# A fused GNN and masked-attention kernel: VectorE's loop over the middle attention chunks written out

### What is the reference?

```python
h = jnp.maximum(_layernorm(x, axis=-1), 0.0)
x = x + _L0_gnn_ref(h, adj, adj, W1, b1, W2, b2)   # mean of 16 picked neighbours, then a two-layer MLP
h = jnp.maximum(_layernorm(x, axis=-1), 0.0)
# _L1_gnn_ref:
q, k, v = h @ Wq.T, h @ Wk.T, h @ Wv.T
scores = jnp.where(adj.T, q @ k.T, -1e30)          # 4096 x 4096
attn = jnp.where(adj.T, jax.nn.softmax(scores, axis=1), 0.0)
x = x + attn @ v
```

### Which lines change?

On VectorE alone, the loop over chunks 1 to 5 becomes five copies of its body in a row. The chunk number is a Python integer in them, so the waits compare semaphores with constants, and there is no branch between the chunks. The loops of ScalarE, TensorE and GpSimd stay, and so do the order and the number of VectorE's arithmetic instructions.

```diff
         running_max(0, KT - 1)
         maxima(0)
         chunk(0, first=True)
-        with dve.Fori(1, NC - 2) as c:
+        for c in range(1, NC - 2):
             chunk(c)
         chunk(NC - 2, more2=False)
         chunk(NC - 1, more=False, more2=False)
```

### What did one profiled run look like?

How to read it: one execution, slowest core, us unless ns; L and a number is a source line. 1 busy time by engine, 2 the same in 40 slices (tenths; PEclk the granted TensorE clock), 3 DMA queues, 4 the chain that set the end, 5 groups by cost and what they waited for, 6 DMA issues and landing times.

```text
span 1167.2 us, 19855 instructions
## 1 busy us (share of the span) xinstructions
PE 1087.1 (93%) x7201; PEld 733.0 (63%) x7201; DVE 908.3 (78%) x1522; ACT 502.7 (43%) x735; POOL 382.6 (33%) x315
## 2 busy tenths in 40 slices
PE   0489999999999999899999999999999999999988
PEld 0377687877455554466666666756756756666677
DVE  8889999999990128887787687697687787787786
ACT  1801312222123122265465365375365465455475
POOL 0201340213202100054254254254344344434344
PEclk9999999999999999999999999999999999999999
DMA  9445444564440101111020020020020020020010
GB/s 212 140 113 141 111 124 127 130 160 105 130 109 1 54 27 38 37 45 28 19 64 29 20 61 20 19 63 27 19 63 27 18 64 18 27 64 28 1 38 19
DMA packets 77153, 74.12 MB, mean 63 GB/s; under 512 B 4881, under 2 KB 71698, under 8 KB 77074
## 3 DMA queue, kind: packets, MB, share of 16 engines
q1 hardware_dynamic: 77074, 73.16, 23.4%
HBM read 47.98 MB, written 8.39 MB: 48 GB/s over the span
## 4 chain that ended last, share of the span: by engine, by line
PE 72%; DVE 14%; issue 7%; ACT 3%; POOL 2%; DMA 1%; SPq 1%; DVEq 0%; ACTq 0%; POOLq 0%
PE banks L1257 22%; PE banks L732 13%; PE banks L1290 8%; PE banks L1294 8%; PE banks L1292 8%; PE banks L746 4%; PE banks L753 4%; DVE small L459 3%; DVE banks L1056 2%; PE banks L802 2%; PE banks L1241 1%; DVE big L1043 1%; POOL rows_a L394 1%; ACT small L1187 1%; DVE adj_pair L1031 1%
## 5 line engine op out<-in xcount | busy, mean ns | idle before, releaser
L997 POOL TENSOR_TENSOR small<-small 128x512 f16<-128x512 f32 x246 | 289.4, 1177 | 410.2 <-ACT small L1195 410.2
L1257 PE MATMUL banks<-small,h2t 128*128 128x512 f16 x1536 | 366.2, 379 | 11.0 <-DVE big L1043 9.0
L1187 ACT ACTIVATE small<-small,exp_bias,exp_scale 128x512 f32<-128x512 f32 x256 | 206.5, 810 | 261.6 <-DVE small L1082 261.6
L732 PE MATMUL banks<-big 128*128 128x256 fp8e3 (+1 forms) x1664 | 240.1, 303 | 47.4 <-DVE big L488 46.3
L1290 PE MATMUL banks<-v_hi,small 128*128 128x257 f16 x1016 | 278.2, 274 | 3.6 <-POOL small L997 2.1
L1294 PE MATMUL banks<-v_hi,small 128*128 128x257 f16 x1016 | 278.1, 274 | 0.0
L1292 PE MATMUL banks<-v_lo,small 128*128 128x256 f16 x1016 | 277.7, 273 | 0.0
L1043 DVE SCALAR_TENSOR_TENSOR big<-adj_pair,banks 128x512 f32<-128x512 uint8 x256 | 175.5, 686 | 115.1 <-PE banks L1257 112.8
L1257 PEld LDWEIGHTS banks<-small,h2t 128*128 128x128 f16 x1536 | 148.4, 98 | 155.9 <-DVE big L1043 18.6
L732 PEld LDWEIGHTS banks<-big 128*128 128x128 f16 x1664 | 160.1, 97 | 122.4 <-issue 48.4
L1082 DVE TENSOR_TENSOR small<-big,banks 128x512 f32<-128x512 f32 x256 | 171.9, 680 | 20.8 <-issue 13.7
(11 more groups left out here) (127 smaller groups left out, 701.6 us busy)
## 6 DMA issues: line engine op xcount, KB each, us to landing
adj_pair<-in_adj SPq DMA_DIRECT2D x64, 256.0 KB, 2.9
adj_pair<-in_adj SPq DMA_DIRECT2D x22, 512.0 KB, 3.7
small<-adj_pair SPq DMA_DIRECT2D x88, 128.0 KB, 3.5
small<-in_adj SPq DMA_DIRECT2D x10, 512.0 KB, 4.4
small<-small SPq DMA_DIRECT2D x40, 128.0 KB, 3.5
h2t<-in_x SPq DMA_DIRECT2D x8, 512.0 KB, 14.3
rows_a<-in_x SPq DMA_DIRECT2D x8, 512.0 KB, 5.2
x_scratch<-rows_b SPq DMA_DIRECT2D x8, 512.0 KB, 4.1
```

The source lines that it names most:

```text
L732: last = nc.tensor.matmul(res_ps[c % 2][:, h, q], h_j[:, k, s, h * P:(h + 1) * P], chosen, start=(k == 0 and s == 0), stop=(k == KT - 1 an ...
L997: nc.gpsimd.tensor_tensor(p_lo[:, slot, :], p_32[:, slot, :], p_hi[:, slot, :], ALU.subtract)\
L1187: nc.scalar.activation(p_32[:, slot, :], p_32[:, slot, :], ACT.Exp, bias=exp_bias[:, :], scale=exp_scale[:, :])\
L1257: last = nc.tensor.matmul(qk_ps[turn(k) % QK_RING], h2t[:, h, s, k * P:(k + 1) * P], t_q[:, h, u, :], start=(n == 0), stop=(n == 5))
```

### What were the times without the change?

| what | value |
|---|---|
| median of 3 runs | 1169.64 us (1169.43 to 1170.06) |
| the profiled execution: its own time | 1169.03 us |
| its span | 1167.2 us |
| TensorE (PE) busy | 1087.1 us, 93% |
| VectorE (DVE) busy | 908.3 us, 78% |
| ScalarE (ACT) busy | 502.7 us, 43% |
| GpSimd (POOL) busy | 382.6 us, 33% |
| mean granted TensorE clock | 0.997 |
| chain that ended last, by engine | PE 72%, DVE 14%, issue 7%, ACT 3% |

### What was predicted before the run?

Inside attention TensorE was taken to set the pace, except at chunk turns, where VectorE's jump back made it run dry. Four turns at 1.54 us gave 6.2 us, less a little: 1163.7 us, range 1162.3 to 1166.3.

### What happened to the run time?

New time over old: 0.9931, so faster.

| | before | after |
|---|---|---|
| median of 6 runs | 1169.85 us (1169.43 to 1172.05) | 1162.02 us (1161.03 to 1162.68) |
| profiled execution: its own time, its span | 1169.03, 1167.2 us | 1161.91, 1160.0 us |
| TensorE busy | 1087.1 us, 93% | 1085.5 us, 94% |
| VectorE busy | 908.3 us, 78% | 906.9 us, 78% |
| chain that ended last | PE 72%, DVE 14%, issue 7% | PE 75%, DVE 14%, issue 5% |

The ratio after to before is 0.9931, 95% interval 0.9918 to 0.9943: between 6.7 and 9.6 us less, 7.8 by the medians. The spans of the two profiled executions differ by 7.2 us.

A forecast was written before the change was run, and what follows sets the result against it.

The forecast's parts named there:

- the yardstick for written-out code: Loop's chunk 1, entered without a jump: first shift 0.20 us after the spread ends, 89.01 us from spread to spread.
- the 6.2 us of its sum: At four turns between chunks, VectorE starting 1.54 us sooner, all of it showing in chunk length: 4 x 1.54 = 6.2 us.
- The reserve of 0.2 us: A little taken off the 6.2 us, since some delay may return in the crowded first microseconds of the chunk.
- The way to the other side: Fetching five straight bodies stalls VectorE 3.4 us per chunk and again mid chunk: about 1175 us; chance of slower 0.04.
- The other engines' loops: TensorE's and ScalarE's loops jump back at these turns too; nothing new expected there, no TensorE jump showing between spread and scores.

### Why was the prediction right in direction and cause, and too small?

**The main cause.** A jump back over a chunk's code at the end of VectorE's loop made VectorE stand still for 3.4 to 3.6 us at each of four turns between chunks. It would have waited 1.7 us there in any case, for the maximum that TensorE spreads; the rest made it late, the masked score banks came free later, and TensorE ran dry. Written out, VectorE has no such stall, and TensorE's idle time behind `mask` in the five chunks fell from 10.5 to 3.5 us; the span fell by 7.2 us. With a body of two chunks, so one jump instead of four, one chunk in five was long, 90.35 us against 88.80, and the kernel took 1163.66 us, where the written-out one took 1162.02. With 3.64 us of idle work on VectorE in place of a jump the chunks behind it took 90.4 us, and with 1.27 us of it they stayed at 88.8; that kernel took 1165.23 us.

**The step that failed: the yardstick for written-out code.** The prediction took the loop's own first chunk, which is entered without a jump, for what a chunk without the loop would do: a first shift 0.20 us after the spread of the maximum ends, and 89.01 us for the chunk. On the jumps it was right. The four chunks behind them had been 90.55, 90.48, 90.49 and 90.68 us, and what these lie above 89.01, 1.54 + 1.47 + 1.48 + 1.67 = 6.16 us, agrees with the 6.2 us of its sum, which had taken the first of them four times. But the first chunk was a loop body too, with wait counts worked out in registers. Written out, its first shift starts 0.03 us after the spread, and it takes 88.81 us. The sum put this term at nothing; it is about 0.2 us in each of five chunks, 1.04 us together: 6.16 + 1.04 = 7.20 us, the whole difference of the spans.

In chunk 1 the term was measured without any jump; behind the jumps it is what is left when the 6.16 us are taken off. Register counts alone explain about half of it: in the kernel with a body of two chunks, a chunk with register counts that follows another chunk inside the body took 88.91 us, 0.11 us more than written out, and the chunk with which the loop starts took 89.03 us. What the other 0.1 us at a loop's start is was not found. The kernel before already showed a sign of the term. Ahead of its first shift chunk 1, in the loop, waited 1.89 us, and chunk 6, written out in the same kernel, 1.72 us:

```profile
1026.69 1.29 DVE L1082 TENSOR_TENSOR small<-big,banks 128x512 f32<-128x512 f32 x2 [1.72 <-PE banks L1309]
```

A stretch of the same kernel that was written out already was the yardstick to take.

**The reserve of 0.2 us.** The prediction took its 6.2 us down a little, because part of the delay might come back in the crowded start of the chunk. Nothing came back: chunks 1 to 5 all take 88.8 us, and chunk 6 is as long as before. With both terms as the traces have them, 7.20 us off the 1169.64 us that it started from, the forecast would have been 1162.4 us and not 1163.7, just inside the range that was given. The measured time, 1162.02 us, lies 0.3 us under the range. The last 0.4 us are less than the runs of the changed kernel differ by (1161.03 to 1162.68 us), and were not traced.

**The way to the other side: straight code has to be loaded too.** The prediction named this as the strongest risk, with 1175 us, a figure for which it shows no sum. It did not come: the five bodies ran without any idle time by issue, and with 28 packets on the instruction queue that changed instead of 41. The packets point the other way. Before, three of about 8 KB each (0.34 MB in 41) came at each jump, two of them at its start while VectorE stood still. A loop of two turns over a single wait, put at the same four turns of the written-out kernel, brought neither packets there nor longer chunks (88.79 to 88.81 us), and the kernel took 1161.97 us. So a jump back does not take 3.4 us by itself: whatever the short one takes lies within the 1.72 us of waiting. The likely reason for the stall is that code has to be loaded again. This is inferred from the packets' places in time and from these two kernels, and is not shown. In the stall ahead of chunk 3 the second packet was through 2.6 us before VectorE went on, and what fills these 2.6 us stays open. A long jump back to code that needs no loading was not tried on VectorE.

The Trainium skill, page "Runtime: NRT & Kernel Launch", section "Instruction fetch mechanics", says that a taken branch to a target outside the page window that the engine holds forces a DMA fetch before execution goes on, and that sequential code is streamed ahead. The trace agrees as far as it goes: packets and 3.4 to 3.6 us of stall at the long jumps; single packets without a stall in the straight code (7 on the queue from 660 to 1020 us); neither at the short jumps. What code the engine held at a jump no run here shows.

**The other engines' loops.** TensorE and ScalarE still jump back at the same turns, and the prediction expected nothing new to come up there. It was right: after the change chunk 1, which no jump leads into, takes 88.81 us, and the four behind their jumps 88.79 to 88.81. These jumps lead back over a whole chunk as well, and in the 6 us around each of the four turns the DMA view of the changed kernel shows no instruction packet.

### What carries over to other kernels?

An engine with time to spare over the whole kernel (VectorE was busy for 78% of the span) can still set the pace for a few microseconds, where the order of work makes everything wait for it. Look at the turn of a loop by itself, and take from its stall what the engine would have waited anyway (here 1.7 of 3.4 us). The yardstick for code without a loop is a stretch without a loop: the first turn of the same loop has no jump before it, but it still has the work of a loop body, 0.2 us in a chunk here. Before writing out a loop on other engines too, see whether its jump delays anything: no chunk was longer behind the jumps of TensorE and ScalarE in this kernel.

### What did the runs show of the hardware?

On VectorE a jump back over the code of one chunk came with 3.4 to 3.6 us of stall, one over two chunks with 3.2 us, and one over a few instructions with nothing that shows behind 1.72 us of waiting. The long jumps brought three instruction packets each, and the kernel with five written-out bodies had fewer packets on that queue than the one with the loop (28 against 41). Wait counts worked out in registers were not free either: 0.16 us at the first shift of a chunk and 0.11 us over a chunk of 88.8 us, and 0.2 us over the chunk with which a loop starts.
